# Six row tiles of the output projection beside the second batch's attention, with one PSUM bank for the attention outputs in turn

## The edit

Six row tiles (`EARLY`) of the output projection, all of the first batch, are made inside the last six groups of attention, up to two matmuls a beat, in a bank of their own. To make room for it both halves of `out_ps` use one bank in turn, and the copies out are called one beat earlier. Beside this, several orders change. At the start the first groups' norms are loaded before the last chunk's stores, the last parts of the projections are made inside the first group, and the bound rows of the second group are written later. Behind attention the rows of x and the shared weights are loaded after the last pair's sums have been spread, and GpSimd divides the last pair first. At the end VectorE, not GpSimd, makes the low parts of the late activations, the fetches come in one run, and fewer tiles are normalized after the last beat.

The diff, cut to its core:

```diff
@@ -150,20 +152,20 @@
                 load_queries(sp, z, parity, 0, parity)
         for n in range(CHUNKS):
+            if n >= 1:
+                store_norms(n - 1)
             store_set(n, 0)
-            if n >= 1:
-                if n == 3:
-
-                    sp.wait_ge(norm_stored, 2 * NORM_STORES * DMA)
-                    for parity in range(2):
-                        for z in range(2):
-                            load_norms(sp, z, parity, 0, parity)
-                store_norms(n - 1)
             if n == 2:
                 load_first(0)
             store_set(n, 1)
             if n == 2:
+
+                sp.wait_ge(norm_stored, 2 * NORM_STORES * DMA)
+                for z in range(2):
+                    load_norms(sp, z, 0, 0, 0)
                 load_first(1)
+                for z in range(2):
+                    load_norms(sp, z, 1, 0, 1)
             store_set(n, 2)
         store_norms(CHUNKS - 1)
...
@@ -352,15 +353,29 @@
         nc.vector.tensor_scalar(loose[:], all_one[:], -SAFE_NORM / 2, None, ALU.is_lt).then_inc(top_done, 1)
         multiply_half(LAST, 1).then_inc(products, 1)
         turn(LAST)
-        make_low(LAST - 1)
+
+    def last_parts(dve, parts_done=(high, LAST + 1), norm_done=(norm_high, CHUNKS)):
+
+
+        before, last = (LAST - 1) % 2, LAST % 2
+
+        dve.wait_ge(high, LAST)
+        nc.vector.tensor_tensor(parts[:, SETS - 1, :, 1, :], rot[before][:], parts[:, SETS - 1, :, 0, :], ALU.subtract).then_inc(low, 1)
         dve.wait_ge(turned, LAST + 1)
         dve.wait_ge(stored[SETS], (CHUNKS - 1) * SET_STORES * DMA)
-        nc.vector.tensor_copy(parts[:, SETS, :, 0, :], rot[LAST % 2][:]).then_inc(high, 1)
-        make_low(LAST)
-        split_norms(CHUNKS - 1)
+        nc.vector.tensor_copy(parts[:, SETS, :, 0, :], rot[last][:]).then_inc(parts_done[0], 1)
+        dve.wait_ge(norm_stored, (CHUNKS - 1) * NORM_STORES * DMA)
+        nc.vector.tensor_copy(norm_hi[0:96], norm[0:96]).then_inc(norm_done[0], 1)
+
+        dve.wait_ge(*parts_done)
+        nc.vector.tensor_tensor(parts[:, SETS, :, 1, :], rot[last][:], parts[:, SETS, :, 0, :], ALU.subtract).then_inc(low, 1)
+
+        dve.wait_ge(*norm_done)
+        nc.vector.tensor_tensor(norm_lo[0:96], norm[0:96], norm_hi[0:96], ALU.subtract).then_inc(norm_low, 1)
     def gpsimd(pool):
+        make_cap(pool)
...
+
+    def write_bound(pool, p):
+
+
         pool.wait_ge(top_done, 3)
-        for p in range(2):
-            for z in range(2):
-                rows = slice(64 * z + 32, 64 * z + 35)
-                nc.gpsimd.tensor_copy(k_st[p][rows, :], bound[rows, 0:1].to_broadcast([3, SEQ])).then_inc(bounded, 1)
-                pool.wait_ge(bounded, 2 * p + z + 1)
+        for z in range(2):
+            rows = slice(64 * z + 32, 64 * z + 35)
+            nc.gpsimd.tensor_copy(k_st[p][rows, :], bound[rows, 0:1].to_broadcast([3, SEQ])).then_inc(bounded, 1)
+            pool.wait_ge(bounded, 2 * p + z + 1)
     def tensor(pe):
...
+                 ("v_st0", [P, KT, VW], F32), ("v_st1", [P, KT, VW], F32), ("gate_raw", [P, KC, EXPERTS], F32))
+    prob, v_st, gate_raw = at[0:SLOTS], at[SLOTS:SLOTS + 2], at[-1]
+    cap, = overlay(nc, place["cap"], ("cap", [P, P], F32))
     wo_raw, = overlay(nc, place["wo_lo"], ("wo_raw", [P, KC, DIM], F32))
     with ExitStack() as until_built:
         ring = [until_built.enter_context(nc.psum_tensor(f"ring{j}", [P, SEQ], F32)) for j in range(3)]
-        out_ps = until_built.enter_context(nc.psum_tensor("out_ps", [P, SEQ], F32))
+
+        out_ps = until_built.enter_context(nc.psum_tensor("out_ps", [P, CHUNK], F32))
+        row_ps = until_built.enter_context(nc.psum_tensor("row_ps", [P, DIM], F32))
     loaded = [sem("loaded0"), sem("loaded1")]
     LOADS, STAGES = 12, 2 * REP
     wo_in, gate_in, gate_made, wo_made, a_made = [sem(n) for n in ("wo_in", "gate_in", "gate_made", "wo_made", "a_made")]
     PIECES = 2 * 3
+    projected, added, counted, averaged = row_sems
     cap_made, k_blank, q_ones, bounded, v_blank = [sem(n) for n in ("cap_made", "k_blank", "q_ones", "bounded", "v_blank")]
     scored, expd, masked, weighed = sem("scored"), sem("expd"), sem("masked"), sem("weighed")
...
@@ -725,7 +757,12 @@
             if g == GROUPS - 1:
                 sp.wait_ge(v_staged, GROUPS)
-                load_x(sp, 1)
+                sp.wait_ge(x_in[1], DMA)
+                load_x(sp, 1, EARLY - TILES)
+            elif g == KV_HEADS:
+
+                sp.wait_ge(v_staged, KV_HEADS)
+                load_x(sp, 1, 0, EARLY - TILES)
             sp.wait_ge(out_copied, 2 * g + 2)
...
@@ -830,13 +871,24 @@
                 dve.wait_ge(a_made, PIECES * pair + piece)
                 nc.vector.tensor_tensor(lo, o, hi, ALU.subtract).then_inc(a_made, 1)
-        nc.vector.tensor_tensor(fold[:], ident[:, 0:EXPERTS], ident[:, EXPERTS:2 * EXPERTS], ALU.add)
-        nc.vector.memset(eps[:], 1e-5)
+        def add_row(t):
+            if t % TILES == 0:
+                dve.wait_ge(x_in[t // TILES], DMA)
+
+            dve.wait_ge(projected, t + 1)
+            nc.vector.tensor_tensor(rows[:, t, :], row_ps[:], rows[:, t, :], ALU.add).then_inc(added, 1)
+            dve.wait_ge(added, t + 1)
+            nc.vector.bn_stats(stats[:, t, :], rows[:, t, :]).then_inc(counted, 1)
...
@@ -845,7 +897,11 @@
                         dve.wait_ge(expd, g * UNITS + 2 * beat + i + 1)
                         nc.vector.tensor_tensor(diag, diag, cap[:].unsqueeze(1).to_broadcast([P, heads, P]), ALU.min
                                                 ).then_inc(masked, 1)
-                if beat == 5:
+                if g == 0 and beat == 2:
+                    last_parts(dve)
+                    nc.vector.tensor_tensor(fold[:], ident[:, 0:EXPERTS], ident[:, EXPERTS:2 * EXPERTS], ALU.add)
+                    nc.vector.memset(eps[:], 1e-5)
+                if beat == 4:
                     copy_out(g, 0)
...
@@ -869,6 +925,7 @@
         def weigh(g, kt, half):
             a, b = span(kt, half)
+            start = half * CHUNK
             if diagonal(kt, half):
                 pe.wait_ge(masked, g * MASKS + masks_until(kt, half))
@@ -876,13 +933,31 @@
                 if half == 0:
                     pe.wait_ge(v_staged, g + 1)
-                if g >= 1:
-
-                    pe.wait_ge(out_copied, 2 * g - 1 + half)
+                if g >= 1 or half == 1:
+
+                    pe.wait_ge(out_copied, 2 * g + half)
             for h in range(REP):
-                last = nc.tensor.matmul(out_ps[VW * h:VW * (h + 1), a:b], v_st[g % 2][:, kt, :],
+                last = nc.tensor.matmul(out_ps[VW * h:VW * (h + 1), a - start:b - start], v_st[g % 2][:, kt, :],
                                         prob_of(kt)[:, h, a - first_of(kt):b - first_of(kt)], start=kt == 0, stop=(kt + 1) * P == (half + 1) * CHUNK)
             last.then_inc(weighed, 1)
+
+        TERMS = [(k, x, w) for k in range(KC) for x, w in ((a_hi[0], wo_hi), (a_hi[0], wo_lo), (a_lo[0], wo_hi))]
+
+        SPREAD = [0, 0, 2, 2, 2, 2, 2, 1, 1, 0]
+
+        def make_row(t, beat):
+            first = sum(SPREAD[:beat])
+            for j in range(first, first + SPREAD[beat]):
+                k, x, w = TERMS[j]
+                if j == 0:
+                    if t == 0:
+                        pe.wait_ge(a_made, PIECES * KC)
+                        pe.wait_ge(wo_made, 2 * KC)
+                    else:
+                        pe.wait_ge(added, t)
+                last = nc.tensor.matmul(row_ps[:], x[:, k, t * P:(t + 1) * P], w[:, k, :], start=j == 0, stop=j == len(TERMS) - 1)
+                if j == len(TERMS) - 1:
+                    last.then_inc(projected, 1)
         for step in range(GROUPS * NB + AHEAD):
...
@@ -904,15 +979,19 @@
                 pe.wait_ge(expd, g * UNITS + 2 * beat + 2)
                 for kt, half in BEATS[beat]:
                     weigh(g, kt, half)
-
-    first = dict(q_st=q_st, k_st=k_st, load_queries=load_queries, load_norms=load_norms, k_blank=k_blank, q_ones=q_ones, bounded=bounded)
+            g, beat = divmod(step, NB)
+            if GROUPS - EARLY <= g < GROUPS:
+                make_row(g - (GROUPS - EARLY), beat)
+
+    first = dict(q_st=q_st, k_st=k_st, load_queries=load_queries, load_norms=load_norms, k_blank=k_blank, q_ones=q_ones, bounded=bounded,
+                 make_cap=make_cap, stage_first=stage_first)
     first_loaded = [(sem, LOADS * DMA) for sem in loaded]
     ended = dict(weighed=(weighed, GROUPS * len(SEGS)), copied=(out_copied, 2 * GROUPS), divided=(a_made, PIECES * LAST_PAIR))
-    return dict(sync=sync, scalar=scalar, gpsimd=gpsimd, vector=vector, tensor=tensor), ended, first, first_loaded, load_x, spread_inverse
+    return dict(sync=sync, scalar=scalar, gpsimd=gpsimd, vector=vector, tensor=tensor), ended, first, first_loaded, load_x, spread_inverse, stage_sums
```

(144 more changed lines are left out.)

79 lines of the change are left out of this document (44 added, 35 removed).

## The computation

```python
# x: (2, 1024, 512); 32 query heads, 8 key/value heads, 16 elements a head
xq, xk, xv = rope(x @ Wq), rope(x @ Wk), x @ Wv          # each key/value head serves 4 query heads
scores = einsum('bqhd,bkhd->bhqk', xq, xk) / sqrt(16)    # causal
out = einsum('bhqk,bkhd->bqhd', softmax(scores), xv).reshape(2, 1024, 512) @ Wo
x = layernorm(x + out)
# shared FFN of 512 and 16 experts of 128, two experts a token
gu = x @ shared_w_gate_up.T; shared = (silu(g) * u) @ shared_w_down.T
probs = softmax(x @ gate_w.T); top 2, renormalized
moe = sum over the two experts of weight * (silu(g_e) * u_e) @ w_down_e
return layernorm(x + shared + moe)
```

## Where the time went without the edit

| | us |
|---|---|
| median of 3 runs | 745.38 (745.22 to 745.48) |
| the profiled execution's own time | 747.8 |
| its span in the trace | 746.0 |
| TensorE busy | 701.8 (94%) |
| ScalarE busy | 433.7 (58%) |
| VectorE busy | 426.4 (57%) |
| GpSimd busy | 177.5 (24%) |

### Profiler output for the unedited kernel

The page is one execution under the profiler, slowest core; times in us unless marked ns, Lnnn a source line. Parts: engine busy times, 40 slices in busy tenths (PEclk is TensorE's granted clock), DMA queues, the critical chain, the costliest instruction groups (busy, mean ns, idle before and its releaser), DMA issues.

```text
span 746.0 us, 12194 instructions
## 1 busy us (share of the span) xinstructions
PE 701.8 (94%) x4349; PEld 439.3 (59%) x4349; DVE 426.4 (57%) x762; ACT 433.7 (58%) x592; POOL 177.5 (24%) x174
## 2 busy tenths in 40 slices
PE   4999859999999999999979999998999999999993
PEld 3777613333333333333358888886777777778882
DVE  2999866454646564564647544572333333444986
ACT  3554449999999999999927443111222222321245
POOL 0534044000000000000008312144322333206881
PEclk9999959999999999999999999999999999999998
DMA  8145977465658675665383216009955555424574
GB/s 311 63 136 176 193 223 182 86 98 98 109 102 125 101 123 94 114 109 86 101 278 129 91 56 212 1 10 364 360 164 165 161 165 167 141 86 125 167 244 155
DMA packets 58284, 109.46 MB, mean 147 GB/s; under 512 B 11568, under 2 KB 23472, under 8 KB 58224
## 3 DMA queue, kind: packets, MB, share of 16 engines
q1 hardware_dynamic: 40864, 70.90, 39.1%
q0 software_dynamic: 6320, 20.71, 9.7%
q10 hardware_dynamic: 11040, 17.04, 6.4%
HBM read 72.19 MB, written 31.98 MB: 140 GB/s over the span
## 4 chain that ended last, share of the span: by engine, by line
PE 70%; issue 8%; ACT 8%; DVE 6%; SPq 4%; DMA 4%; POOL 0%; ACTq 0%; DVEq 0%
PE out_ps L883 13%; PE bank L1701 11%; PE ring L866 11%; PE bank L1572 11%; ACT prob L758 6%; PE bank L1711 5%; PE bank L1532 5%; PE bank L1617 5%; PE bank L1682 3%; PE acc L446 2%; DVE prod L279 2%; SPq L131 1%; DMA x_g<-x_scratch,table 1%; PE bank L1543 1%; DVE prob L846 1%
## 5 line engine op out<-in xcount | busy, mean ns | idle before, releaser
L758 ACT ACTIVATE prob<-ring 128x1024 f32<-128x1024 f32 (+1 forms) x320 | 266.5, 1022 | 3.6 <-PE ring L866 3.6
L883 PE MATMUL out_ps<-prob,v_st 128*32 128x512 f32 (+3 forms) x1536 | 158.6, 500 | 2.3 <-DVE prob L846 1.3
L866 PEld LDWEIGHTS ring<-q_st,k_st 64*128 64x128 f32 x768 | 66.6, 187 | 137.1 <-ACT prob L758 91.3
L866 PE MATMUL ring<-q_st,k_st 64*128 64x512 f32 (+3 forms) x768 | 131.3, 412 | 9.2 <-DMA q_st<-m_scratch 6.5
L846 DVE TENSOR_TENSOR prob<-prob,cap 128x256 f32<-128x256 f32 (+1 forms) x192 | 100.0, 539 | 68.3 <-ACT prob L758 66.7
L1701 PE MATMUL bank<-w_all,x_t 128*128 x376 | 91.7, 387 | 0.1
L1701 PEld LDWEIGHTS bank<-w_all,x_t 128*128 128x128 f32 x376 | 67.7, 190 | 9.3 <-issue 0.3
L1263 ACT ACTIVATE gate<-bank 128x128 f32<-128x128 f32 x47 | 13.0, 277 | 102.0 <-PE bank L1701 102.0
L1110 POOL DMA_INDIRECT x_g<-x_scratch,table x47 | 44.6, 950 | 97.5 <-PE bank L1682 95.8
L883 PEld LDWEIGHTS out_ps<-prob,v_st 128*32 128x32 f32 x1536 | 33.6, 108 | 42.5 <-issue 27.6
L1461 DVE TENSOR_TENSOR acts<-bank,gate 128x128 f32<-128x128 f32 x47 | 13.7, 292 | 77.8 <-ACT gate L1263 77.8
(11 more groups left out here) (224 smaller groups left out, 1128.5 us busy)
## 6 DMA issues: line engine op xcount, KB each, us to landing
y_scratch<-y ACTq DMA_DIRECT2D x47, 256.0 KB, 2.5
q_scratch<-parts SPq DMA_DIRECT2D x32, 256.0 KB, 3.5
q_st<-q_scratch SPq DMA_DIRECT2D x32, 256.0 KB
w_all<-in_w_gate_up SPq DMA_DIRECT2D x16, 512.0 KB, 8.9
k_st<-k_scratch SPq DMA_DIRECT2D x96, 64.0 KB
q_st<-q_scratch SPq DMA_DIRECT2D x32, 128.0 KB
rows<-in_x SPq DMA_DIRECT2D x4, 1024.0 KB, 9.7
o_c<-o_t SPq DMA_DIRECT2D x64, 64.0 KB, 3.8
```

The costliest lines, as they stand in the source:

```text
L758: nc.scalar.activation(prob_view(kt, j, a, b), score_view(ring[n % 3], kt, half, j), ACT.Exp, scale=SCALE).then_inc(expd, 1)
L866: last = nc.tensor.matmul(view[:, 2 * z + jj if j is None else z, :], k_st[parity][rows, kt * P:(kt + 1) * P], q_st[parity][rows, jj, a:b] ...
L883: last = nc.tensor.matmul(out_ps[VW * h:VW * (h + 1), a:b], v_st[g % 2][:, kt, :], prob_of(kt)[:, h, a - first_of(kt):b - first_of(kt)], s ...
```

## Timing with the edit

New time over old: 1.023, so slower.

The changed kernel takes 763.35 us (760.53 to 763.51) beside 745.43 us for the kernel before: a ratio of 1.023, with a 95% interval of 1.0206 to 1.0255. It is slower by 18 us. The profiled execution has a span of 761.4 us, against 746.0 us. The medians lie 17.9 us apart and the two spans 15.4 us, as the profiled execution of the kernel before took 747.8 us, 2.4 us above its median. So a single difference between these two traces is uncertain by up to some 2 us.

A forecast was written before the change was run, and what follows sets the result against it. During attention ScalarE and TensorE were taken as almost equally full, ScalarE's exponentials running without a gap. Sum: 745.4 + 8 (tiles in attention) - 13.5 (behind it) - 4 (start) - 2.5 (tail) = 733.4 us, range 725 to 741.

The forecast's parts named there:

- A tile beside attention: Last six attention groups: twelve matmuls, 2.77 us, exceed TensorE's slack by 1.2 us; six groups pay 7 us, 8 with shared bank.
- The slack: TensorE's spare time in an attention group: some seven wide beats with 0.22 us waits, estimated at 1.6 us.
- Behind attention 13.5 us were to be saved: Between attention's end and the second batch's first row tile: 31 us before, 16 to 18 us after, 13.5 us saved.
- the 31 us from the last copy to the ninth tile: Behind attention, kernel before: 374.32 to 405.31 for eight row tiles, including VectorE's 5.85 us wait for the sums' transfer.
- The start: Before attention: TensorE's 6.46 us wait for the norms' load goes, bound rows then decide at about 97, 4 us less.
- The tail: Kernel's end: ScalarE normalizes two tiles afterwards, not five in 3.64 us; last low part leaves GpSimd; 2.5 us less.
- The way to slower: Attention: single bank makes TensorE wait about 0.7 us twice per group, 22 us over sixteen; 754 us; chance of slower 0.05.

## Afterwards

### Why the prediction was wrong

It said 733.4 us and faster; the kernel takes 763.35 us, 18 us more than before.

The main cause: six row tiles, of twelve matmuls each, were moved from a place where TensorE had time for them, behind attention, into groups in which it had almost none. There they cost 20.0 us. Behind attention, from the last copy of attention's outputs to the first matmuls of the shared FFN's gate, their absence gained nothing: 64.7 us, where it had been 63.8 us. With the tiles put back behind attention, in the old order, and all else kept, the kernel took 743.58 us, beside 746.04 us for the kernel before. With one matmul in place of twelve for each tile, and the bank, the copies and VectorE's sums left in place, it took 744.35 us.

- **A tile beside attention was to cost 1.2 us beyond TensorE's slack, 8 us in all with the shared bank.** This step failed. A group with a tile takes 19.95 us where one without takes 16.73 us. Two sizes were wrong. The tile was priced at 2.77 us, which is twelve matmuls in a row. Spread over seven beats (a group has ten), each visit to it adds 0.2 us, and it costs about 4.2 us: five visits of 0.66 us and two of 0.43 us. With four matmuls in each of three visits a group fell to 19.16 us and the kernel to 756.64 us. The slack was taken as 1.6 us, by a count of waits of 0.22 us. Those were waits of the weight loads, which run beside the matmuls, and no measure of TensorE's free time. By 4.16 us less the 3.22 us that a group grew the slack is 0.9 us, and with three visits, 3.39 us less 2.43 us, it is 1.0 us.
- **Behind attention 13.5 us were to be saved.** This step failed too and is the larger part of the error, 14.4 us beside 12.0 us. From the last copy to the gate it took 63.8 us before and 64.7 us after. The last pair's chain (sums moved, reciprocal, two trips through memory, three GpSimd operations) holds the second batch's first tile until 21.2 us after the last copy, where 16 to 18 us had been estimated. Then ScalarE waits 13.7 us for the shared weights, which GpSimd asks for only behind its first division. The prediction named this wait and gave it no price. TensorE stood idle meanwhile, its granted clock fell to 0.50 for 8.2 us, and some 2.4 us of the stage are due to that. With the weights asked for at attention's end the kernel took 757.8 us, 5.6 us less.
- **So the old place of the tiles was nearly free.** With the weights asked for early in both, copy to gate took 59.0 us without the six tiles there and 59.6 us with them; with late weights, as in the changed kernel, it took 64.7 us and 66.5 us. The prediction read the 31 us from the last copy to the ninth tile as work to be removed. With early weights the ninth tile started 26.1 us after the last copy without the six tiles and 26.5 us with them: that time is the length of the chain that runs beside the tiles.
- **The start was to save 4 us.** In the changed kernel's trace 3.7 us are there in the third group and 3.0 us in the tenth. In the traces of six more kernels with the same start it is 5.6 to 6.3 us in the third group, so the step was right in its direction and its size is open by some 2 us.
- **The tail was to save 2.5 us.** From the gate to the end 2.5 us are gone, but that the number fits is luck. From the first matmuls of the late shared FFN to the end, where the changes to the tail lie, it is 1.5 us, and 1.5 us in all six experiments as well. The other 1.0 us came between the gate and the end of the experts. What the tail's single changes brought is not shown.
- **The way to slower was the shared bank, 0.7 us twice in every group.** The side was right and the reason wrong. Groups without a tile take 16.73 us for 16.63 us before, 0.1 us each; the whole of this rival would be 1.6 us, not 22 us.

The change held a gain of its own under the loss: with the move undone and the weights asked for early the kernel took 736.39 us, 9.65 us below the kernel before beside it. The two traces lie 11.6 us apart, as the trace of the kernel before is of a slower execution than its median: 4.7 us of it up to the last copy, 4.2 us from there to the gate and 2.7 us behind it. In the middle part TensorE kept the full granted clock, 1.00 where it had been 0.97.

### What to carry to other kernels

Before work is moved out of a stage, find what else in it has a fixed length. If a chain of transfers runs beside the work, the move gains only what the work is longer than the chain. Here six tiles were worth 0.6 us with early weights and 1.8 us with late ones. Work that is slipped in between matmuls of another shape is priced by its visits as well as by its matmuls, 0.2 us each here, and the slack that takes it up is to be measured over a whole group in the matmuls' own time, not counted from waits of the weight loads. A transfer that an engine waits for in program order holds everything behind that wait: ask for it at the first moment that its place is free, and count what it does to the small transfers beside it: here the ninth tile came 4.9 us later after the last copy, and the stage was 5.7 us shorter all the same.

### What the runs showed of the hardware

- Full-array matmuls put between matmuls on parts of the array cost TensorE 0.2 us a visit beside their own time: four took 1.13 us, two 0.66 us, one 0.43 us, at the full granted clock and with 0.227 us from one full matmul to the next. TensorE's busy share in the profile, 94% before and 93% after, shows neither this nor the little slack that was left.
- With work in the wait TensorE also kept its clock here. From the last copy to the gate the mean granted clock was 1.00 with all tiles behind attention and early weights, and 0.86 with six of them gone. In the changed kernel it was 0.50 from 408.0 to 412.5 us, after five idle stretches of 0.8 to 2.2 us, and from 425.1 to 433.3 us, behind one of 6.7 us; a tile of twelve matmuls took 4.56 us there and 2.77 us at the full clock.
- Small transfers took longer beside bulk ones: the 32 KB of the inverted sums landed in 1.4 us in the changed kernel and in 2.1 us in the one with the tiles back and late weights, with no bulk transfer beside them; in 3.6 and 3.9 us with 3 MB of weights beside them; and in 8.0 us in the kernel before, where 3 MB of weights and 2 MB of x had been asked for in the 12 us before. The Trainium skill, "DMA: Bandwidth & Descriptors", Queues, rings and completion order, says that each DMA engine takes turns between its queues packet by packet. By that rule a small transfer waits its turn behind the packets of every busy queue, and these numbers agree with it, though no run separates it from other causes.
